# Cross-attention scores on 64 array rows, the two heads of a pair alternating

**Trace summary.** The page is one execution under the profiler, slowest core; times in us unless marked ns, Lnnn a source line. Parts: engine busy times, 40 slices in busy tenths (PEclk is TensorE's granted clock), DMA queues, the critical chain, the costliest instruction groups (busy, mean ns, idle before and its releaser), DMA issues.

```text
span 1044.4 us, 17939 instructions
## 1 busy us (share of the span) xinstructions
PE 986.8 (94%) x5588; PEld 654.9 (63%) x5588; DVE 497.9 (48%) x1257; ACT 406.2 (39%) x664; POOL 126.0 (12%) x353
## 2 busy tenths in 40 slices
PE   5799999789999999979999999999999999999997
PEld 3567667544444444357776766777676677777675
DVE  5266666368788888533323233332333333233331
ACT  1233333346667667623332332332333233223321
POOL 2134344101111101100000000000000000000000
PEclk8699999689999999989999999999999999999999
DMA  4465665723333223000000000000000000000000
GB/s 128 129 168 149 157 169 136 169 57 83 83 82 82 67 64 77 3 0 3 3 5 5 0 5 5 3 3 5 5 0 5 5 1 4 5 5 0 6 6 6
DMA packets 62118, 49.30 MB, mean 47 GB/s; under 512 B 5564, under 2 KB 54924, under 8 KB 62092
## 3 DMA queue, kind: packets, MB, share of 16 engines
q1 hardware_dynamic: 48848, 37.37, 14.8%
q10 hardware_dynamic: 13244, 11.59, 4.0%
HBM read 31.77 MB, written 16.78 MB: 46 GB/s over the span
## 4 chain that ended last, share of the span: by engine, by line
PE 86%; DVE 5%; issue 2%; ACT 2%; POOL 1%; ACTq 1%; DMA 1%; POOLq 0%; SPq 0%; DVEq 0%
PE bank L800 30%; PE bank L785 17%; PE bank L690 7%; PE bank L678 6%; PE bank L617 6%; PE bank L793 4%; PE bank L568 3%; PE bank L521 3%; PE bank L575 2%; PE bank L557 2%; ACT arena L912 2%; PE bank L538 2%; PE bank L700 1%; PE bank L527 1%; PE bank L551 1%
## 5 line engine op out<-in xcount | busy, mean ns | idle before, releaser
L800 PE MATMUL bank<-w13T,x2T 128*128 128x352 f32 x1152 | 360.4, 461 | 0.0
L800 PEld LDWEIGHTS bank<-w13T,x2T 128*128 128x128 f32 x1152 | 215.9, 191 | 102.7 <-issue 1.2
L1134 DVE SCALAR_TENSOR_TENSOR arena<-bank,comb,silu 128x176 f32<-128x176 f32 x288 | 101.9, 395 | 251.4 <-ACT silu L959 251.3
L959 ACT ACTIVATE silu<-bank 128x352 f32<-128x352 f32 x144 | 66.9, 464 | 346.7 <-PE bank L800 346.7
L1045 DVE TENSOR_REDUCE nmax<-bank 128x2 f32<-128x512 f32 x256 | 164.5, 686 | 50.9 <-PE bank L617 49.2
L785 PE MATMUL bank<-w2T,hidT 128*128 128x256 f32 (+1 forms) x800 | 187.7, 379 | 0.0
L785 PEld LDWEIGHTS bank<-w2T,hidT 128*128 128x128 f32 (+1 forms) x800 | 144.5, 190 | 17.1
L912 ACT ACTIVATE arena<-bank 128x1024 f32<-128x1024 f32 x128 | 126.8, 1015 | 12.9 <-PE bank L678 12.8
L455 POOL TENSOR_SCALAR veps<-mv 128x1 f32<-128x1 f32 x48 | 10.6, 221 | 646.2 <-DVE mv L1149 462.7
L617 PE MATMUL bank<-ks,qs 128*128 128x256 bf16 x512 | 80.3, 278 | 3.8 <-DMA qs<-x_parts 2.9
L954 ACT COPY hidT<-bank 128x512 f32<-128x512 f32 (+1 forms) x112 | 60.5, 540 | 50.9 <-PE bank L793 50.9
(11 more groups left out here) (121 smaller groups left out, 867.7 us busy)
## 6 DMA issues: line engine op xcount, KB each, us to landing
x_parts<-xpt SPq DMA_DIRECT2D x64, 128.0 KB, 2.3
qs<-x_parts SPq DMA_DIRECT2D x32, 256.0 KB, 4.1
c_parts<-cpt SPq DMA_DIRECT2D x64, 96.0 KB, 3.7
ks<-c_parts SPq DMA_DIRECT2D x32, 192.0 KB, 3.4
aT_all<-in_L_ffn_w ACTq DMA_DIRECT2D x16, 352.0 KB
arena<-in_L_ffn_w ACTq DMA_DIRECT2D x2, 1408.0 KB, 8.9
c_in<-in_ctx SPq DMA_DIRECT2D x32, 64.0 KB, 3.2
c_in<-in_ctx SPq DMA_DIRECT2D x16, 128.0 KB, 3.6
```

The costliest lines, as they stand in the source:

```text
L800: mm = pe.matmul(o, x2T[p][:, c, :], w13T[:, c, n, g * G:(g + 1) * G], start=(c == 0), stop=(c == DC - 1))
L959: act.activation(silu[(g + p) % 2][:, :], bG[(g + p) % 2], ACT.Silu).then_inc(s_si, 1)
L1134: ins = dve.scalar_tensor_tensor(out=hid[:, e * I:(e + 1) * I], in0=bU[(g + p) % 2][:, k * I:(k + 1) * I], scalar=comb[p][:, e:e + 1], in1 ...
```

**Timings so far.**

- time, median of 3 runs (lowest, highest): 1041.52 us (1040.63, 1043.19)
- the profiled execution: time, span: 1046.22 us, 1044.4 us
- PE busy: 986.8 us (94%), 5588 matmuls
- DVE busy: 497.9 us (48%)
- ACT busy: 406.2 us (39%)
- L617 (`head_scores`), PE: 80.3 us, 512 matmuls of 128x256
- L678 (`pair_scores_T`), PE: 74.1 us, 256 matmuls of 128x512
- L1045 (`head_max`), DVE: 164.5 us, 256
- L912 (`exps`), ACT: 126.8 us, 128

**Task.**

```python
def _L0_xattn_ref(q, k, v, gamma):      # q: (32, 64, 256); k = v = context (32, 64, 256)
    qh = q.reshape(B, 8, 8, 256); kh = k.reshape(B, 8, 8, 256); vh = v.reshape(B, 8, 8, 256)
    qk = jnp.einsum('bhdq,bhdl->bhql', qh, kh) * scale
    sm = jax.nn.softmax(qk, axis=-1)
    ret = jnp.einsum('bhql,bhdl->bhdq', sm, vh)
    return gamma * ret.reshape(B, 64, 256)
...
x = _layernorm(x + _L0_attn_ref(x, ...))
x = _layernorm(x + _L0_xattn_ref(x, ctx_2048, ctx_2048, gamma))
x = _layernorm(x + _L0_ffn_ref(x, ...))
```

**Change tried.** The scores of a pair are computed by one function, chunk by chunk with the two heads alternating, each on its own half of the rows only. `pair_scores_T` runs four matmuls of 256 columns on half the rows in place of two of 512 columns on all rows. The order of `prob2` follows.

```diff
--- before.py
+++ after.py
@@ -99,7 +99,7 @@
 
         arena = sb("arena", [P, DC * NI])
         w2_in = arena[:, 0:DC * NI].rearrange("p (c i) -> p c i", c=DC)
-        prob2 = arena[:, 0:4 * 4 * D].rearrange("p (n c h q) -> p n c h q", n=4, h=2, c=DC)
+        prob2 = arena[:, 0:4 * 4 * D].rearrange("p (n h c q) -> p n h c q", n=4, h=2, c=DC)
         o_sb = [arena[:, 4096 + b * 1024:4096 + b * 1024 + 512] for b in range(NB)]
         rec2 = sb("rec2", [P, DC * H])
         qs = [sb(f"qs{p}", [P, 2, NB * NPAIR, D], BF16) for p in range(3)]
@@ -610,13 +610,18 @@
 
             sS = (b1, b2)
 
-            def head_scores(u, t, b, h, p):
-                pe.wait_ge(s_mx, H * u + h + 1)
-                r, j = h % 2, b * NPAIR + h // 2
-                for c in range(DC):
-                    mm = pe.matmul(sS[h % 2][:, c * D:(c + 1) * D], qs[p][:, r, j, c * P:(c + 1) * P], ks[p][:, j, :],
-                                   start=True, stop=True)
-                mm.then_inc(s_sc, 1)
+            def pair_scores(u, t, b, k, p):
+
+                j = b * NPAIR + k
+                for c in range(DC):
+                    for r in range(2):
+                        if c == 0:
+                            pe.wait_ge(s_mx, H * u + 2 * k + r + 1)
+                        rows = slice(HALF * r, HALF * r + KS)
+                        mm = pe.matmul(sS[r][:, c * D:(c + 1) * D], qs[p][rows, r, j, c * P:(c + 1) * P], ks[p][rows, j, :],
+                                       start=True, stop=True)
+                        if c == DC - 1:
+                            mm.then_inc(s_sc, 1)
 
             def loaded2(p, i):
                 pe.wait_ge(s_qs[p], STACK * (i + 1))
@@ -648,8 +653,7 @@
                 if j == 5:
                     loaded2(0, 0)
                 if 5 <= j < 5 + H:
-                    for n in range(2 * (j - 5), 2 * (j - 4)):
-                        head_scores(n // H, 0, n // H, n % H, 0)
+                    pair_scores((j - 5) // NPAIR, 0, (j - 5) // NPAIR, (j - 5) % NPAIR, 0)
 
 
             pe.wait_ge(s_w2a, -(-NC // 2) + 1)
@@ -675,8 +679,10 @@
                 pe.wait_ge(s_ex, NPAIR * u + k + 1)
                 j = b * NPAIR + k
                 for c in range(DC):
-                    mm = pe.matmul(sT[k % 2][:, c * 2 * D:(c + 1) * 2 * D], ks[p][:, j, c * P:(c + 1) * P], qs[p][:, :, j, :],
-                                   start=True, stop=True)
+                    for r in range(2):
+                        rows = slice(HALF * r, HALF * r + KM)
+                        mm = pe.matmul(sT[k % 2][:, (2 * r + c) * D:(2 * r + c + 1) * D], ks[p][rows, j, c * P:(c + 1) * P],
+                                       qs[p][rows, r, j, :], start=True, stop=True)
                 mm.then_inc(s_tp, 1)
 
             def weigh2(u, b, g, c, p):
@@ -688,7 +694,7 @@
                 for n in range(4):
                     h = 4 * g + n
                     mm = pe.matmul(b0[32 * n:32 * n + 32, g * D:(g + 1) * D], vs[p][:, c, b * H + h, :],
-                                   prob2[:, h // 2, c, h % 2, :], start=(c == 0), stop=(c == DC - 1))
+                                   prob2[:, h // 2, h % 2, c, :], start=(c == 0), stop=(c == DC - 1))
                 if c == DC - 1:
                     mm.then_inc(s_pg, 1)
 
@@ -708,35 +714,33 @@
                     u = NB * t + b
                     following = left or b == 0
 
-                    def ahead(*heads):
+                    def ahead(k):
                         if left:
-                            for h in heads:
-                                head_scores(u + 2, t + 1, b, h, p1)
+                            pair_scores(u + 2, t + 1, b, k, p1)
 
                     pair_scores_T(u, b, 1, p)
                     pair_scores_T(u, b, 2, p)
-                    ahead(2, 3)
+                    ahead(1)
                     if following:
                         if b == 0 or left:
                             pe.wait_ge(s_v2, t + 1 + b)
                         turn_max2(u + 1)
                     pair_scores_T(u, b, 3, p)
                     weigh2(u, b, 0, 0, p)
-                    ahead(4, 5)
+                    ahead(2)
                     if left and b == 0:
                         pe.wait_ge(s_n2T, u + 2)
                         turn_values(t + 1, p1, i + (p + 1) // 3)
                     weigh2(u, b, 0, 1, p)
                     weigh2(u, b, 1, 0, p)
-                    ahead(6, 7)
+                    ahead(3)
                     weigh2(u, b, 1, 1, p)
                     if following:
                         pair_scores_T(u + 1, 1 - b, 0, p1 if b else p)
                     if left > b:
                         if b:
                             loaded2(p2, i + (p + 2) // 3)
-                        for h in range(2):
-                            head_scores(u + 3, t + 1 + b, 1 - b, h, p2 if b else p1)
+                        pair_scores(u + 3, t + 1 + b, 1 - b, 0, p2 if b else p1)
                     turn_sums(u, b)
 
             turn_max2(0)
@@ -744,8 +748,7 @@
             turn_values(0, 0, 0)
             pair_scores_T(0, 0, 0, 0)
             loaded2(1, 0)
-            for h in range(2):
-                head_scores(2, 1, 0, h, 1)
+            pair_scores(2, 1, 0, 0, 1)
             tiles3(pe, step2)
 
 
@@ -909,7 +912,7 @@
             def exps(u, k):
                 act.wait_ge(s_tp, NPAIR * u + k + 1)
                 act.wait_ge(s_pg, 2 * u + k // 2 + 1)
-                act.activation(prob2[:, k, :, :, :].rearrange("p c h q -> p (c h q)"), sT[k % 2][:, :], ACT.Exp,
+                act.activation(prob2[:, k, :, :, :].rearrange("p h c q -> p (h c q)"), sT[k % 2][:, :], ACT.Exp,
                                scale=SCALE).then_inc(s_ex, 1)
 
             def step2(t, p, left, i):
```

**After the run.** About level: a run takes 0.43% more time than it did.

The changed kernel takes 1046.42 us (median of 9 runs, 1044.57 to 1049.58); the kernel before took 1041.52 us. The ratio is 1.0043, with a 95% interval of 1.0023 to 1.0062: it is slower by 0.4%. Both kernels scatter by 5 to 6 us from run to run (nine runs of the kernel before reach from 1040.63 to 1046.35 us; the lowest times of the two kernels are 3.9 us apart). In the execution before, the cross-attention's first score started at 206.63 us, after it at 201.60 us; nothing of the code ahead of it differs. In the kernel of the last experiment, whose code is the same up to that point, it started at 201.31 us: this part of the scatter arises ahead of the changed code.

What follows compares the result with a forecast made beforehand. It took VectorE's maxima, with a 0.45 us gap per pair, to bound the changed kernel. +2.8 us ahead of the loop, about 1 us back in it and 0.5 at the end were summed as +1.5 to +3: 1044.5 us, range 1038 to 1053.

Steps and rivals of the forecast that it cites:

- VectorE, not TensorE, would set a unit of the loop: Steady cross-attention loop: VectorE's work plus a gap per pair makes a unit 6.98 us, or 7.00 with the copy.
- the cost of the hand-over: Each pair of heads: second chunk of head 2k waits behind head 2k+1's first, costing VectorE a gap of about 0.45 us.
- the gap of each pair: VectorE between pairs of maxima: 0.06 us release, 0.05 to 0.1 issue, 0.27 matmul, 0.05 start, about 0.45 us.
- the loss ahead of the loop: Ahead of the loop: eight pairs at 1.29 + 0.45 us end at about 220.5 us instead of 217.7, +2.8 us.
- the TensorE time saved: In the loop: overlapping half-row matmuls cut L617's spacing and L678's pair to about 0.3 us, some 1.7 us a unit.
- about 1 us back in the loop: Steady loop: the 28 units together gain about 1 us, although TensorE has time to spare.
- 0.5 us back in the last units: Last units, with no scores ahead: they give back about 0.5 us.
- The sum: Whole kernel: loss ahead of the loop less gains in the loop and last units, given as +1.5 to +3 us.
- The way to a faster time: TensorE sets the period, gap 0.35 us: 28 units shrink 0.25 us, kernel 1037 us; chance of over 0.3% faster 0.19.
- the two halves of the array overlap: Cross-attention scores: matmuls on alternating 64-row halves overlap as in self-attention, eight taking 1.03 us against four full-row at 1.13.

Runs made afterwards that it cites:

- the last experiment: The kernel before with only the transposed scores on half the rows, scores for the maxima head by head on all rows: 1037.36 us, ratio 0.9953.

**Why the prediction was right in its range and wrong about the clock.**

The main cause of the outcome: ahead of the loop, where the maxima of the first two units run between transposes of the weights, the changed kernel needs 14.22 us instead of 11.04 us, and with what follows up to the first normalise 3.9 us more. (A unit is one batch row, and its normalise, the division by the sums, closes it.) Two causes lie on top of each other up to the last of these maxima, and each alone costs nearly all of it. The scores on half the rows left TensorE's granted clock at 0.50 (1.2 GHz), and a pair's scores and four transposes then fill 1.78 us. The new order of the heads leaves VectorE a gap of 0.49 us before each pair, and 1.29 + 0.49 is 1.78 us again. With the first 16 heads computed in the four combinations it took, from the first score to the last of their maxima and, in brackets, to the first normalise:

| | head by head | alternating |
|---|---|---|
| all rows (clock at 0.93 or more from 4 to 6 us after the first score) | 11.04 us (24.76) | 14.82 us (28.19) |
| half the rows (clock at 0.50 until 24 to 25 us after it) | 13.83 us (28.53) | 14.22 us (28.63) |

The upper left one is the kernel before, the lower right one the changed kernel. A kernel with only the transposed scores on half the rows has neither cause ahead of the loop and took 11.40 us (25.50). With the new order alone, ahead of the loop, the kernel took 1044.9 us (ratio 1.0024, 1.0005 to 1.0043).

In the loop a gain and a loss cancel. With only the transposed scores on half the rows the 28 steady units took 191.36 us, 6.1 less than before. With the scores for the maxima on half the rows as well, head by head, they took 192.13 us. The alternating order, added to that, makes it 197.14 us: 5.0 us of loss.

Point by point:

- *The prediction said that VectorE, not TensorE, would set a unit of the loop, at 6.98 to 7.00 us instead of 7.02.* The length is right, and so is the cost of the hand-over; that VectorE alone sets the unit is not what the trace shows. Most units take 6.95 to 7.04 us, where they took 7.01 to 7.11, and 28 units take 197.14 us, where they took 197.43. Much of the saved TensorE time became idle time: 16.9 us ahead of the scores for the maxima, 3.8 us before. In the chain of waits of two units (405 to 420 us) the exponentials on ScalarE hold 26.2% of the time and the maxima 10.0%, where the kernel before had TensorE alone on it. The cost of the hand-over was shown by taking the new order out, in the loop and ahead of it, and leaving the half rows: the 28 units fell to 192.13 us, and the kernel to 1039.9 us (ratio 0.9987, 0.9968 to 1.0006).
- *It put the gap of each pair at 0.45 us,* from 0.06 of release, 0.05 to 0.1 of issue, 0.27 of a matmul and 0.05 to start. Measured: 0.38, 0.44 and 0.57 us in the loop, 0.49 ahead of it at full clock. Nearly right in size: in a unit without a copy the three gaps add up to 1.39 us, forecast 1.35. The mechanism is seen where the first matmul of a pair has run ahead and the other three wait for the last maximum. The gap of 0.57 us is in part another wait: TensorE had stood 0.29 us for ScalarE's exponentials just before those scores.
- *It put the loss ahead of the loop at 2.8 us, by this gap.* The size was nearly right (3.2 us), the reason incomplete. This is the step that failed: it took the clock of that stage to be that of the kernel before. That the number came close all the same is no merit of the sum, which had only one of the two causes; it came close because the two do not add up, and the one that it had costs as much alone (14.82 us up to the last maximum). In the changed kernel the chain of waits has TensorE alone on it from 203.4 to 212.7 us, at half speed, and with the first 16 heads put back to head by head on half the rows next to nothing came back (28.53 us against 28.63, 1048.5 us in all).
- *It had no term for the stretch from the first transposed score to the first normalise.* That took 11.14 instead of 10.28 us, 0.9 us more. The clock, at 0.66 on average there against 0.84, does not explain it by itself: with half rows and head by head in the loop too the clock was at 0.67 and the stretch took 10.22 us. With only the first 16 heads head by head it took 11.05 us. So this loss, too, goes with the alternating order in the loop, which is already at work in the first unit; each of these lengths is from one trace.
- *It put the TensorE time saved at some 1.7 us of a unit.* Less came: from 240 to 420 us TensorE was busy for 179.20 us before and for 163.54 us after, some 0.6 us of a unit. Since ScalarE and VectorE stand in the chain of waits by then, the smaller saving need not have cost time; no run tests that.
- *It expected about 1 us back in the loop.* 0.3 us came. Three of the units took about 0.4 us longer than their neighbours (7.38 to 7.42 us), each once in six units, as often as the loop of three tiles turns; at one of them VectorE idled 0.29 us with nothing to wait for. In the kernel before the longest such unit took 7.14 us. That the turn of the loop now shows because VectorE has no slack is an explanation from the trace, and no run tested it.
- *It expected 0.5 us back in the last units.* 0.4 us came.
- *The sum was +1.5 to +3 us, the forecast 1044.5 us with a range of 1038 to 1053.* Measured: 1046.4 us, inside the range, but 4.9 us above the kernel before and so above the sum; the stages add up to +3.2 us in the profiled executions. The terms as they were given (+2.8, -1, -0.5) make only +1.3 us, and the forecast took the upper end of its sum, +3, without a term for it. It landed as near as it did partly by luck: less came back in the loop than it had put there, and 0.9 us were lost where it had no term. The way to a faster time that it named, TensorE setting the period with a gap of 0.35 us, did not come about.

That the two halves of the array overlap held, for both kinds of scores. In the timeline of the changed kernel, the transposed scores of two pairs in a row (eight matmuls of 51 rows) take 0.61 us; in the kernel before the same work, four full-row matmuls of 512 columns, took 1.03 us. In the chain of waits of the loop a pair's four matmuls for the maxima take 0.36 to 0.37 us where they run together, before 0.44 to 0.54 us. The line of the kernel before, then that of the changed one:

```profile
428.08 1.03 PE L678 MATMUL bank<-qs,ks 128*128 128x512 bf16 x4
```

```profile
412.86 0.61 PE L684 MATMUL bank<-qs,ks 51*128 51x256 bf16 x8
```

The part of the change that does this alone, with the scores for the maxima as before, made the kernel 0.5% faster (1037.4 us, ratio 0.9953, 0.9932 to 0.9975). So the change joins a gain and losses. The Trainium skill, page "TensorEngine Tiling (Array Packing)", section "PSUM Bottleneck", says that tiling makes TensorE faster but not the engines that read the results; this case agrees, with VectorE's maxima at 164.5 us before and 164.8 after.

What stays open: the changed loop with the first 16 heads as before (all rows, head by head) was not tried, so that both causes together explain the loss ahead of the loop rests on the four combinations above and not on a run that takes both out of the changed kernel. And why scores on half the rows leave the clock low is not shown, only that they do, in each of the three kernels whose scores for the maxima run on half the rows, and in none of the three where these run on all rows (one of which has the transposed scores on half the rows).

**What to carry to other kernels.**

When two buffers take turns between a producer and a consumer, keep the order in which one can be refilled while the other is read: interleaving the two producers' matmuls ties both buffers to the later release, and costs a gap for each pair as soon as the consumer is the slower one. Use the overlap of row halves where the consumer is not next in line (here the transposed scores), and split such a change in its parts before judging it. After a stall, look at the granted clock of the first microseconds: a stage in which it has to come back may be the wrong place for matmuls on half the rows.

**What the runs showed of the hardware.**

The granted clock does not follow busy time alone. In all six profiled kernels (before, changed, and four in between) the clock was at 0.50 soon after the first score, behind a wait for transfers, with the same four transposes between the pairs of scores. With scores on all 128 rows it was at 0.93 to 1.00 in the window from 4 to 6 us after the first score (three kernels). With scores on 48 rows it stayed at 0.50 until 24 to 25 us after the first score (three kernels), while TensorE was busy for 2.00 of 2.00 us in four or more windows in a row. The price for four transposes was 1.11 us instead of 0.60 us, in the changed kernel and in the kernel before:

```profile
207.48 1.11 PE L650 MATMUL bank<-ident,arena 128*128 128x128 f32 x4
```

```profile
211.91 0.60 PE L645 MATMUL bank<-ident,arena 128*128 128x128 f32 x4
```

Behind the pause that follows the maxima the clock was at 0.50 in the full-row kernels too, and was back about 18 us after the first score in the kernel before and about 21 us after it in the other two. The Trainium skill, page "TensorE: Matmul & The Clock Gate", section "Part 1: The HAM clock gate (the "warmup" mystery)", tells of two levels, 1.2 and 2.4 GHz, and of activity that releases the lower one. The two levels are those seen here. That a busy TensorE is enough is not borne out by the half-row kernels.
